# Probability-value products of attention issued as two head halves, around the scores for the maximum

**Profile.** One profiled execution on the slowest core, in us unless ns is written; L12 is line 12 of the kernel. 1 busy time (PEld: TensorE's weight loads), 2 busy tenths in 40 slices (PEclk: granted clock), 3 DMA queues, 4 the chain that ended last, 5 costly groups with the idle time before them and its releaser, 6 DMA issues.

```text
span 1293.0 us, 26974 instructions
## 1 busy us (share of the span) xinstructions
PE 1154.8 (89%) x9154; PEld 454.7 (35%) x9154; DVE 896.2 (69%) x1418; ACT 901.3 (70%) x1324; POOL 853.7 (66%) x1114
## 2 busy tenths in 40 slices
PE   2888899999999989999999876888899999999995
PEld 0222222232322222223223232344345555555553
DVE  6987799899989989999999654776633333333331
ACT  1686798899989878888888942655345556655663
POOL 6455566885699899999992327868625555555553
PEclk9998899999999999999999988989989999999998
DMA  4388755464646455556554599983126666666664
GB/s 132 96 240 243 216 164 161 132 189 146 181 123 194 129 170 149 171 158 190 148 172 122 156 248 178 164 147 96 60 90 112 117 115 115 117 112 118 124 118 69
DMA packets 163148, 190.11 MB, mean 147 GB/s; under 512 B 63742, under 2 KB 97534, under 8 KB 163016
## 3 DMA queue, kind: packets, MB, share of 16 engines
q1 hardware_dynamic: 142248, 146.46, 42.3%
q0 software_dynamic: 18592, 37.73, 16.4%
q10 hardware_dynamic: 2176, 4.19, 1.3%
HBM read 109.15 MB, written 70.24 MB: 139 GB/s over the span
## 4 chain that ended last, share of the span: by engine, by line
PE 53%; DMA 12%; POOL 11%; issue 7%; ACT 6%; DVE 5%; SPq 5%; POOLq 0%; ACTq 0%; DVEq 0%
PE o_ps L765 15%; PE f_gu_ps L1907 10%; PE score_ps L727 7%; PE score_ps L746 7%; PE f_down_ps L1926 5%; DMA out_dram<-f_x,ids_all 4%; ACT probs L644 3%; DVE neg_max L573 2%; POOL list_dram L1301 2%; ACT o_sb L651 2%; SPq L263 2%; PE f_gu_ps L1818 1%; PE f_down_ps L1838 1%; DMA o_dram<-o_sb 1%; POOL list_dram L1291 1%
## 5 line engine op out<-in xcount | busy, mean ns | idle before, releaser
L573 DVE TENSOR_REDUCE neg_max<-score_ps 128x2 f32<-128x1024 f32 x512 | 606.7, 1213 | 66.7 <-PE score_ps L727 62.4
L644 ACT ACTIVATE probs<-score_ps 128x1024 f32<-128x1024 f32 x512 | 522.2, 1023 | 96.9 <-PE score_ps L746 90.0
L765 PE MATMUL o_ps<-probs,v_t 128*32 128x256 f32 x4096 | 333.1, 397 | 18.2 <-ACT o_sb L651 16.5
L727 PE MATMUL score_ps<-stack 48*128 48x512 f16 x1024 | 205.3, 398 | 44.0 <-DMA stack<-split_dram 28.7
L746 PE MATMUL score_ps<-stack 50*128 50x512 f16 x1024 | 202.9, 393 | 5.8 <-DMA stack<-nm_rows 4.1
L1365 POOL DMA_INDIRECT out_dram<-f_x,ids_all x71 | 112.5, 1584 | 135.2 <-ACT f_x L1734 58.9
L1591 DVE SCALAR_TENSOR_TENSOR f_hid<-f_gu_ps,up_scale_all,f_gate 128x256 f32<-128x256 f32 x71 | 34.3, 483 | 208.6 <-ACT f_gate L1725 208.6
L1907 PE MATMUL f_gu_ps<-gate_up,f_xt 128*128 x636 | 146.7, 380 | 0.0
L765 PEld LDWEIGHTS o_ps<-probs,v_t 128*32 128x32 f32 x4096 | 82.8, 108 | 158.7 <-issue 150.5
L746 PEld LDWEIGHTS score_ps<-stack 50*128 50x128 f16 x1024 | 49.2, 93 | 204.5 <-issue 111.6
L1926 PE MATMUL f_down_ps<-f_down,f_hid_t 128*128 x426 | 103.4, 379 | 0.0
(11 more groups left out here) (269 smaller groups left out, 1609.9 us busy)
## 6 DMA issues: line engine op xcount, KB each, us to landing
stack<-split_dram SPq DMA_DIRECT2D x384, 64.0 KB, 2.3
split_dram<-split_sb SPq DMA_DIRECT2D x64, 256.0 KB, 3.6
o_dram<-o_sb SPq DMA_DIRECT2D x128, 128.0 KB, 4.0
x_in<-in_x_dram SPq DMA_DIRECT2D x32, 256.0 KB, 3.6
ctx_sb<-in_ctx_dram SPq DMA_DIRECT2D x32, 256.0 KB, 4.0
gate_up<-in_L_ffn_gate_up_w_dram SPq DMA_DIRECT2D x8, 1024.0 KB, 6.8
num<-o_dram SPq DMA_DIRECT2D x32, 256.0 KB
x_again<-in_x_dram SPq DMA_DIRECT2D x32, 256.0 KB
```

The costliest lines, as they stand in the source:

```text
L573: nc.vector.tensor_reduce(neg_max[:, t % 2, pair // 2, :, column_of:column_of + 1], score_ps[:, (2 * n) % SCORE_RING], AX.X, ALU.max, nega ...
L644: nc.scalar.activation(probs[:, n % PROBS_RING], score_ps[:, slot], ACT.Exp, scale=1.0 / SCORE_SCALE)\
L727: last = nc.tensor.matmul(score_ps[:, (2 * n) % SCORE_RING, half], stack[rows, t % 2, 0, pair, g * P:(g + 1) * P], stack[rows, t % 2, 1, p ...
L765: last = nc.tensor.matmul(o_ps[row:row + SLOT, cols], v_t[:, t % 2, g, 2 * pair + half, :], probs[:, n % PROBS_RING, half, q * L // 2:(q + ...
```

**Timings so far.**

- median of 3 runs: 1292.62 us
- the profiled execution's own time: 1294.89 us
- span of its profile: 1293.0 us
- TensorE matmuls (PE) busy: 1154.8 us, 89%
- VectorE (DVE) busy: 896.2 us, 69%
- ScalarE (ACT) busy: 901.3 us, 70%
- GpSimd (POOL) busy: 853.7 us, 66%
- mean granted TensorE clock: 0.97 of full speed

**Task.**

```python
qh = q.reshape(b, NUM_HEADS, d, lq)          # q: layernorm of x; k and v: ctx; 8 heads, d = 16
kh = k.reshape(b, NUM_HEADS, d, lk)
vh = v.reshape(b, NUM_HEADS, d, lk)
s = SCALE * jnp.log(k_length.astype(jnp.float32))[:, None, None, None]
attn = jnp.einsum('bhdq,bhdk->bhqk', qh, kh)
attn = jax.nn.softmax(s * attn, axis=-1)
out = jnp.einsum('bhqk,bhdk->bhdq', attn, vh)
...
x = x + attention(layernorm(x), ctx_2048, ctx_2048, itok_B_779_1933)
x = x + ffn(layernorm(x), ...)
```

**Patch.**

`attend` issues the products of one head of the pair instead of both. In each step, the products of head half 0 now stand between the scores and the scores for the maximum, and those of head half 1 behind the scores for the maximum. The last product of half 1 still signals `pv_done`. The number of matmuls, their shapes, their column groups and their data stay as they were, and so do the waits of the other engines.

```diff
-        def attend(n):
+        def attend(n, half):
...
             cols = slice(L // 2 * (pair % 2), L // 2 * (pair % 2 + 1))
-            for half in range(2):
-                for q in range(2):
-                    row = SLOT * (2 * half + q)
-                    last = nc.tensor.matmul(o_ps[row:row + SLOT, cols], v_t[:, t % 2, g, 2 * pair + half, :],
-                                            probs[:, n % PROBS_RING, half, q * L // 2:(q + 1) * L // 2],
-                                            start=(g == 0), stop=(g == KT - 1), tile_position=(0, row))
-            last.then_inc(pv_done, 1)
+            for q in range(2):
+                row = SLOT * (2 * half + q)
+                last = nc.tensor.matmul(o_ps[row:row + SLOT, cols], v_t[:, t % 2, g, 2 * pair + half, :],
+                                        probs[:, n % PROBS_RING, half, q * L // 2:(q + 1) * L // 2],
+                                        start=(g == 0), stop=(g == KT - 1), tile_position=(0, row))
+            if half == 1:
+                last.then_inc(pv_done, 1)
...
                 if live(b):
                     scores(n)
+                if n > 0:
+                    attend(n - 1, 0)
                 if n + STEPS + 1 < STEPS * B:
                     scores_for_max(n + STEPS + 1)
                 if n > 0:
-                    attend(n - 1)
+                    attend(n - 1, 1)
...
-        attend(STEPS * B - 1)
+        for half in range(2):
+            attend(STEPS * B - 1, half)
```

**Effect.** Slower: a run takes 19.4% more time than it did.

The changed kernel took 1547.07 us (median of 4 runs, 1545.36 to 1550.49) against 1294.47 us of the kernel before (median of 4): a ratio of 1.1936, 95% interval 1.1906 to 1.1965, about 253 us more. The forecast was 1525 us in a range of 1470 to 1570.

What follows compares the result with a forecast made beforehand. TensorE's own order of work was taken as the bound in attention: a step grows 0.46 us, from 1.35 to 1.81, making 235 us over 511 steps. 1293 + 235 = 1528 us, taken as 1525, range 1470 to 1570.

Steps and rivals of the forecast that it cites:

- TensorE's own order is close to the limit: Attention phase: TensorE's three sets take 1.18 us of a 1.35 us step; the maximum takes 1.21 on VectorE.
- a set lasts two passes however many column groups work: Products in attention: a half set on two column groups still takes two passes, 0.54 us against 0.57 for the whole.
- The sizes: Attention step after the change: scores 0.32, half 0.54, scores for the maximum 0.32, half 0.54, extras 0.09; 1.81 us.
- Transposes and the wait for the copy of the output: TensorE's extra work in an attention step, put at about 0.09 us on top of 1.72 us.
- the chains through VectorE and ScalarE cost nothing more: Attention step: these chains need less than the longer step, so their waits vanish in it but give nothing back.
- The way to the other side: Attention: half sets cost half of 0.57 us and fill TensorE's waits; step 1.31 us, kernel 1272 us; chance of faster 0.02.
- The middle case: Attention: halves at half the price plus two more exposed weight loads of 0.11 us; some 1360 us, slower too.

**Why the prediction was right.**

**Main cause.** The change made attention slower because each half set keeps only two of the array's four column groups at work and still lasts both passes of an fp32 product. It costs 0.56 us from its start to the next set, where the whole set with twice the products cost 0.57. Two such sets in a step instead of one lift TensorE's own sequence from 1.18 to 1.75 us. Shown from both sides: the kernel before with half the products left out in three of four steps took 1300.67 us against 1300.19, so the second half was free while it shared a set; and with the same order and the same number of sets, but each half set spread over all four column groups, a step took 1.49 to 1.50 us instead of 1.90 (400 to 700 us, TensorE at its higher clock), though its sets hold twice as many records.

**That TensorE's own order is close to the limit** held. Before, its three sets took 1.18 of 1.33 to 1.37 us a step; after, its four sets follow each other, waiting almost only for the copy of the output (29.8 us over the phase), and VectorE's idle time in front of the maximum rose from 62.4 to 294.0 us over the span.

**That a set lasts two passes however many column groups work** held. It was read from the starts of eight records of the whole set: four together, the other four within 0.3 us. The half set of the changed kernel does the same with two and two, here from 521.03 to 521.25 and then to 521.30 us:

```profile
L764 PE MATMUL o_ps<-probs,v_t x2: 403/403/403, 521.0 to 521.0; 128*32 128x256 f32 x2
L764 PE MATMUL o_ps<-probs,v_t x4: 379/391/403, 521.0 to 521.3; 128*32 128x256 f32 x4
```

The Trainium skill, "TensorEngine Tiling (Array Packing)", section "Theoretical Speedup", gives a small dimension of 32 or less a tiling factor of 4 and a speedup of up to 4 times. The traces agree that records run side by side, for eight of 0.38 to 0.40 us fit into 0.57 us; they do not measure the factor, as no run has the products one after another. And they show what empty column groups lose: two groups at work take 0.56 us for half the products.

**The sizes** were a little low. A half set was put at 0.54 us, on the ground that fewer weight loads would take something off, and took 0.56. Transposes and the wait for the copy of the output were put at 0.09 us a step and took 0.11: 1.86 less 1.75. The 0.09 was an estimate without a row of its own. The step came to 1.86 us instead of 1.81, and the base was 1.37 over the whole phase instead of 1.35 in one stretch of it. The difference, 0.497 us before rounding, makes 254 us over 511 steps, where 0.46 and 235 us were forecast.

**That the chains through VectorE and ScalarE cost nothing more** was right for the changed kernel, where the sets take 1.75 of the 1.86 us, but it hid a price that a smaller change would have paid: the whole set moved in front of the scores for the maximum, without a split, took 1335.1 us against 1300.19, 2.5% more. That is 0.07 us a step over all 512 steps, and 0.11 (1.44 against 1.33) between 400 and 700 us. In the same stretch the added set boundary, with all column groups in use, made 0.05 to 0.07 us more (1.49 to 1.50 against 1.44). The rest, 0.40 us of 0.57, goes with the empty column groups. These parts are differences between kernels with different limits, and they do not simply add up in one kernel.

**The way to the other side**, that half sets cost half and fill TensorE's waits, falls with the same runs. The middle case, half the price plus an exposed weight load of 0.11 us for each half set, 1360 us, is close to what the half sets cost when they use all column groups: there a half set took 0.35 us and a step 1.49 to 1.50. With such a split from batch 4 on the kernel took 1383.26 to 1422.46 us, part of it at the lower clock.

**What to carry to other kernels.**

Matmuls on separate column groups are one unit: split them along the axis that keeps every group busy (here the queries: four products of 128 in each half, at 0.35 us a set), not along the one that was laid across the groups. The better split is still no gain here: from batch 4 on it took 1383.38 us in the median of its three shortest runs against 1294.14 us without a split. Before moving a piece of work between two others, see from the records' starts whether its parts run side by side; if they do, half of it can cost as much as all of it (0.56 against 0.57 us here). And a place in the order that lies in a loop of three engines has a price even for work that stays whole.

**What the runs showed of the hardware that was not expected.**

TensorE's clock did not rise with dense work alone. In every kernel the matmuls begin at the lower level (1.2 GHz; scores 0.61 us long instead of 0.39). The kernel before had left it by 48 us, the changed kernel by 51 us. The split with all four column groups in each half set ran at it until 383 us; from 43 us on TensorE waited 6 us in all there. Stretches of that run (us, busy of PE, PEld, DVE, ACT, POOL, granted clock, DMA share, GB/s):

```profile
100.00:200.00 100.00, 98.67 (x868) 28.49 (x871) 54.47 (x54) 49.90 (x62) 37.80 (x80) 1.00 0.53 162
200.00:300.00 100.00, 98.67 (x863) 28.91 (x865) 53.79 (x52) 51.88 (x66) 31.47 (x47) 1.00 0.31 91
400.00:500.00 100.00, 95.62 (x1364) 37.07 (x1365) 86.19 (x86) 82.45 (x108) 59.42 (x89) 1.00 0.51 147
```

PE was busy 98.67% of the time in the 200 us from 100 to 300, which hold only 85 steps (the 300 us from 400 to 700 hold 200), at a granted clock that is shown as 1.00 in all three stretches. So the column of the clock can be wrong, and the start-to-start times of one kind of set are the safer sign: 0.54 against 0.32 us for the scores. The rise came with a stretch of matmuls of another kind, which sum squares of weights:

```profile
381.68 0.66 PE L762 MATMUL o_ps<-probs,v_t 128*32 128x128 f32 x8
382.67 1.29 PE L775 MATMUL turn_ps<-w_squares,ones 128*128 128x512 bf16 x3 [0.33 <-issue]
383.89 0.39 PE L744 MATMUL score_ps<-stack 50*128 50x512 f16 x2
```

A longer stretch of the same matmuls at 303 to 306 us in the same run did not bring it:

```profile
303.08 1.49 PE L775 MATMUL turn_ps<-w_squares,ones 128*128 128x512 bf16 x3 [0.33 <-issue]
305.44 1.01 PE L775 MATMUL turn_ps<-w_squares,ones 128*128 128x512 bf16 x2 [0.88 <-DVE w_norm L577]
306.39 0.61 PE L744 MATMUL score_ps<-stack 50*128 50x512 f16 x2
```

The Trainium skill, "TensorE: Matmul & The Clock Gate", section "What's actually happening", says that the default state is throttled and that activity releases the throttle; by this rule a TensorE that is busy for 98.67% of the time should stand at the higher level. The run disagrees for 340 us, from 43 to 383. The same page of the Trainium skill warns in "Seeing it yourself" that trace events of the clock on trn2 have been seen to be unreliable and that the gate has been seen stuck; the column of 1.00 beside half speed agrees. What in this order of sets kept the clock down, and whether the matmuls at 383 us had a part in its rise, stays open: no run varied it.

With the split begun only at batch 4, when the clock had long been at the higher level, it fell back, so it isn't a thing of the start alone. Before it fell TensorE had waited twice, 2.02 us for a transfer and 0.49 us for the copy of the output:

```profile
152.43 0.39 PE L744 MATMUL score_ps<-stack 50*128 50x512 f16 x2 [2.02 <-DMA stack<-nm_rows]
154.66 0.65 PE L762 MATMUL o_ps<-probs,v_t 128*32 128x128 f32 x8 [0.49 <-ACT o_sb L649]
```

The kernel before falls too, behind waits of 1.57 and 1.77 us at 147 and 150 us, but it is back at the higher level at 156 us. The four-group split stayed at the lower one from 155 to 249 us; there the rise came 2 us behind the same stretch of weight squares that had not brought it in the full split at 303 us. So what sets this order apart is less the fall than the slow return. The two-group split, with matmuls of twice the length in each set, showed no such stay (granted clock 0.91 in 100 to 200 us from batch 4 on, against 0.92 in the kernel before).
